# Graph layer: count blocks of six, eight or ten destinations, the own part loaded during the last product stage, the one-tile chunk last

**Profiler page.** How to read it: one execution, slowest core, us unless ns; L and a number is a source line. 1 busy time by engine, 2 the same in 40 slices (tenths; PEclk the granted TensorE clock), 3 DMA queues, 4 the chain that set the end, 5 groups by cost and what they waited for, 6 DMA issues and landing times.

```text
span 1289.1 us, 25628 instructions
## 1 busy us (share of the span) xinstructions
PE 1081.3 (84%) x7395; PEld 730.5 (57%) x7395; DVE 947.3 (73%) x2611; ACT 603.7 (47%) x1305; POOL 912.1 (71%) x923
## 2 busy tenths in 40 slices
PE   4775057789898899899899989889999999979987
PEld 3554023367676666566666656566666666656644
DVE  7988678867767488788588888857788767463275
ACT  6885573434343455565265655635566534000032
POOL 4788647777777777677777767777777777757345
PEclk9776579999999999899999989999999999989978
DMA  6355542256666655555655545465555557876543
GB/s 208 119 200 236 208 144 59 59 140 181 183 183 178 177 156 154 139 150 147 175 154 155 151 130 156 132 185 143 150 139 151 144 142 215 206 187 171 158 87 122
DMA packets 92303, 202.15 MB, mean 157 GB/s; under 512 B 29010, under 2 KB 41504, under 8 KB 90219
## 3 DMA queue, kind: packets, MB, share of 16 engines
q1 hardware_dynamic: 66692, 143.40, 36.5%
q0 software_dynamic: 25472, 57.11, 18.3%
HBM read 168.21 MB, written 32.22 MB: 155 GB/s over the span
## 4 chain that ended last, share of the span: by engine, by line
PE 40%; POOL 21%; DVE 13%; issue 12%; DMA 7%; ACT 5%; DVEq 1%; SPq 0%; POOLq 0%; ACTq 0%
PE ps L1534 17%; POOL q L757 17%; PE ps L1515 9%; PE ps L1487 8%; DMA q<-node_table,src_g 5%; PE ps L1490 2%; ACT hot_b L891 2%; POOL big L745 2%; PE ps L1539 1%; DVE q L1201 1%; POOL big L734 1%; DVE big L1192 1%; ACT hot_b L894 1%; DVE mask L1167 1%; DVE big L1179 1%
## 5 line engine op out<-in xcount | busy, mean ns | idle before, releaser
L757 POOL DMA_INDIRECT q<-node_table,src_g x796 | 772.8, 971 | 283.6 <-issue 217.0
L1534 PE MATMUL ps<-big,q 128*128 128x298 bf16 (+2 forms) x2940 | 468.6, 299 | 0.4 <-ACT sstage L902 0.4
L891 ACT ACTIVATE hot_b<-iota_b,q 128x128 bf16<-128x128 bf16 x847 | 269.7, 389 | 381.8 <-PE ps L1515 381.5
L1515 PE MATMUL ps<-q,hot_b 128*128 128x490 bf16 (+1 forms) x847 | 240.0, 378 | 92.3 <-DVE q L1201 30.4
L1534 PEld LDWEIGHTS ps<-big,q 128*128 128x128 bf16 x2940 | 266.8, 99 | 84.9 <-issue 2.9
L1487 PE MATMUL ps<-mask,q 128*128 128x96 f32 x1592 | 252.7, 282 | 48.2 <-DVE mask L1167 47.0
L1201 DVE TENSOR_SCALAR q<-iota_a,q 128x490 bf16<-128x490 f16 (+1 forms) x847 | 264.6, 360 | 24.1 <-issue 12.8
L1192 DVE TENSOR_TENSOR big<-big,ps 128x490 f32 (+1 forms) x358 | 232.3, 649 | 45.1 <-PE ps L1515 44.2
L1487 PEld LDWEIGHTS ps<-mask,q 128*128 128x128 f32 x1592 | 216.1, 193 | 80.5 <-DVE mask L1167 68.1
L1167 DVE TENSOR_TENSOR mask<-eq,q 128x192 f32<-128x192 bf16 x398 | 141.8, 356 | 131.1 <-DMA q<-node_table,src_g 91.4
L1515 PEld LDWEIGHTS ps<-q,hot_b 128*128 128x128 bf16 x847 | 70.9, 97 | 201.1 <-DVE big L1192 69.5
(11 more groups left out here) (145 smaller groups left out, 756.4 us busy)
## 6 DMA issues: line engine op xcount, KB each, us to landing
q<-product_parts SPq DMA_DIRECT2D x245, 388.0 KB
product_parts<-big SPq DMA_DIRECT2D x12, 1552.0 KB, 5.2
q<-node_table,src_g POOLq DMA_INDIRECT x796
node_table<-big SPq DMA_DIRECT2D x12, 280.0 KB, 3.2
own_part<-big SPq DMA_DIRECT2D x12, 256.0 KB, 3.3
out_dram<-q SPq DMA_DIRECT2D x12, 256.0 KB, 2.2
dense_columns<-q SPq DMA_DIRECT2D x3, 596.0 KB
big<-dense_columns SPq DMA_DIRECT2D x3, 596.0 KB, 5.9
```

The lines of the kernel that those rows point to most:

```text
L757: pool.indirect_dma_start(out=ring[:, t % R, :], out_offset=None, in_=table, in_offset=bass.IndirectOffsetOnAxis(ap=src_g[:, t:t + 1], axi ...
L891: last = nc.scalar.activation(hot_b[:, b % 2, i, :], iota_b[:, :], ACT.Abs, bias=nkey_b[:, t:t + 1])
L1515: nc.tensor.matmul(ps[:, 1 + c.number % 2, 0:n], hot_b[:, ct // HB % 2, ct % HB, :], hot_a[:, ct % HA, 0:n], start=(t == 0), stop=(t == c. ...
L1534: last = nc.tensor.matmul(ps[:, 3 + m, 0:n], c[:, LEAD + P * (MIX * part + m):LEAD + P * (MIX * part + m + 1)], counts[k % 2][:, a, c0:c1] ...
```

**Old kernel.**

| | before |
|---|---|
| median of 3 runs | 1283.65 us (1282.77 to 1287.54) |
| the profiled execution: its own time, its span | 1290.85 us, 1289.1 us |
| granted TensorE clock, mean | 0.928 of full speed |
| busy: TensorE | 1081.3 us (84%) |
| busy: VectorE | 947.3 us (73%) |
| busy: GpSimd | 912.1 us (71%) |
| busy: ScalarE | 603.7 us (47%) |

**Computes.**

```python
h = relu(layernorm(x))
H = gelu(h @ W1.T + b1)
W_tar = gelu(H[src] @ WA.T) @ WB.T                      # 4 weights per edge
cross = H[src][:, :, None] * W_tar[:, None, :]
agg = gelu(segment_sum(cross, dst))
out_edge = einsum('ehm,em->eh', agg[dst], W_tar)
agg_node = segment_sum(out_edge, dst) / max(count(dst), 1)
out = x + gelu(concat([agg_node, H])) @ W2.T + b2
```

**Patch.** Count blocks are six destinations wide for chunks 0, 1 and 5, eight for chunk 2, and ten as before for 3 and 4 (before: ten, eight for chunk 5). A group has four edge tiles in chunk 0 and two in chunk 1 (before six and three). The groups are 411 in place of 358, the edge tiles 848 in place of 847. Gather groups and count groups of chunk 0 are dealt out anew over the stages. The nodes' own part (49 tiles of 64 KB) is loaded in three pieces in slots 18, 28 and 39 of stage 5; before, it was loaded in five pieces in the output part. The output part's chunk of one tile, (48, 49), comes after (0, 4). Left out of the diff: the branch for other inputs also waits for the own part and loads it again.

```diff
@@ -24,10 +24,10 @@
 EDGE = [0, 100, 400, 698, 996, 1294, 1536]
 K = len(EDGE) - 1
 WIDE = [EDGE[k + 1] - EDGE[k] for k in range(K)]
-FROM = [0, 191, 388, 516, 617, 705]
+FROM = [0, 190, 388, 516, 617, 705]
 TO = [204, 404, 528, 630, 717, 781]
-GSZ = [6, 3, 2, 2, 2, 1]
-CWS = [10, 10, 10, 10, 10, 8]
+GSZ = [4, 2, 2, 2, 2, 1]
+CWS = [6, 6, 8, 10, 10, 6]
 CW = max(CWS)
 S = K - 1
 LOWEST = EDGE[2]
...
@@ -74,8 +74,8 @@
 WROWS = MIX * SPL
 
 PRE = 30
-GATHERS = [36, 62, 80, 82, 84, 54]
-LOW_GROUPS = [0, 0, 16, 14, 4, 0]
+GATHERS = [36, 54, 78, 80, 82, 68]
+LOW_GROUPS = [0, 0, 24, 22, 5, 0]
 assert sum(GATHERS) == NG and len(GATHERS) == S + 1 and DT * P == D0
 assert sum(LOW_GROUPS) == GROUPS[0] and len(LOW_GROUPS) == S + 1
...
@@ -408,7 +408,8 @@
         own_ready = sem("own_ready")
         own_added = sem("own_added")
         own_stored = sem("own_stored")
-        OWN = [(12, 20), (20, 40), (4, 12), (40, NT), (0, 4)]
+        OWN = [(0, 16), (16, 32), (32, NT)]
+        OWN_AT = [18, 28, 39]
         own_loaded = [sem(f"own_loaded{i}") for i in range(len(OWN))]
 
         gathered = [sem(f"gathered{i}") for i in range(R)]
...
@@ -483,7 +484,7 @@
         def x_part(c):
             return next(i for i in range(XP) if 4 * c < XQ[i + 1])
 
-        ETILES = [(a, a + 4) for a in (12, 16, 20, 24, 28, 32, 36, 4, 8)] + [(40, 44), (44, 48), (48, NT), (0, 4)]
+        ETILES = [(a, a + 4) for a in (12, 16, 20, 24, 28, 32, 36, 4, 8)] + [(40, 44), (44, 48), (0, 4), (48, NT)]
         NE = len(ETILES)
         FIRST_LATE = 9
         GELU = [c for c in range(NE) if ETILES[c][0] >= DT]
...
@@ -585,6 +586,15 @@
                     sp.wait_ge(evacuated, EV * (s - 1))
                     sp.dma_start(dense_d[:, :, EDGE[k]:EDGE[k + 1]], stage[:, :, 0:WIDE[k]]).then_inc(dense_stored, 16)
                     sp.dma_start(sums_d[:, EDGE[k]:EDGE[k + 1]], sstage[:, 0:WIDE[k]]).then_inc(dense_stored, 16)
+                if s == S and a in OWN_AT:
+                    i = OWN_AT.index(a)
+                    o0, o1 = OWN[i]
+                    freed = -(-o1 * D // (PITCH[1] // 2))
+                    assert freed + CB <= a
+                    sp.wait_ge(own_stored, 16 * NCH)
+                    sp.wait_ge(most_ready, NAB)
+                    sp.wait_ge(unit_done, NT * (S - 1) + freed)
+                    sp.dma_start(x_own[:, o0:o1, :], own[:, o0:o1, :]).then_inc(own_loaded[i], 16)
                 if s == S and a == 9:
                     sp.wait_ge(dense_stored, 32 * (S - 1))
                     sp.dma_start(w2a_sb, w2t[:, 0, :]).then_inc(ld_w2a, 16)
...
@@ -643,20 +655,15 @@
                              parts_e.rearrange("p m s a -> p (m s) a")).then_inc(general_stored, 16)
                 sp.wait_ge(general_stored, 64)
                 sp.dma_start(weights_e, weights_d[:, SPLIT:CUT]).then_inc(general_loaded, 16)
-                sp.wait_ge(general_loaded, 80)
+                sp.dma_start(x_own, own).then_inc(general_loaded, 16)
+                sp.wait_ge(general_loaded, 96)
             sp.wait_ge(unit_done, S * NT)
-            sp.wait_ge(own_stored, 16 * NCH)
-
-            def load_own(i):
-                a = slice(*OWN[i])
-                sp.dma_start(x_own[:, a, :], own[:, a, :]).then_inc(own_loaded[i], 16)
 
             def store_out(c):
                 a0, a1 = ETILES[c]
                 sp.wait_ge(res_ready, c + 1)
                 sp.dma_start(out[:, a0:a1, :], res[:, c % 2, 0:a1 - a0, :]).then_inc(res_stored[c % 2], 16)
 
-            load_own(0)
             sp.wait_ge(added, NG)
             sp.dma_start(sums_d[:, CUT:NN], acc[0:NP, MIX, CUT - D0:NN - D0]).then_inc(late_sums_stored, 16)
             sp.wait_ge(evacuated, EV * (S - 1) + EV_LAST)
...
@@ -665,7 +672,6 @@
             for cols_l, nodes, _ in LATE:
                 sp.dma_start(sums_l[:, :, cols_l], sums_d[:, nodes].rearrange("r (p a) -> p r a", p=P))\
                     .then_inc(late_sums_loaded, 16)
-            load_own(1)
             store_out(0)
             sp.wait_ge(late_weights_ready, 1)
             for cols_l, nodes, _ in LATE:
...
@@ -676,10 +682,7 @@
             sp.wait_ge(late_weights_stored, 32)
             for _, nodes, at_l in LATE:
                 sp.dma_start(weights_l[:, at_l], weights_d[:, nodes]).then_inc(late_weights_loaded, 16)
-            load_own(2)
             store_out(3)
-            load_own(3)
-            load_own(4)
             for c in range(4, NE):
                 store_out(c)
             sp.wait_ge(res_stored[0], 16 * ((NE + 1) // 2))
...
@@ -1239,6 +1242,11 @@
                     lk, hk = (r[:, GROUP0[k]:GROUP0[k] + GROUPS[k]] for r in (low, high))
                     link(nc.vector.scalar_tensor_tensor(lk, hk, float(EDGE[k + 1] - 1), lk, ALU.min, ALU.subtract))
                 chained()
+                for k in range(K):
+                    if CWS[k] < CW:
+                        lk = low[:, GROUP0[k]:GROUP0[k] + GROUPS[k]]
+                        link(nc.vector.tensor_scalar_add(lk, lk, float(CW - CWS[k])))
+                chained()
                 link(nc.vector.tensor_reduce(marks[:, 0:1], low[:, 0:GROUP0[K - 2]], axis=AX.X, op=ALU.max))
                 link(nc.vector.tensor_reduce(marks[:, 1:2], low[:, GROUP0[K - 2]:CGG], axis=AX.X, op=ALU.max))
                 chained()
...
@@ -1319,7 +1327,7 @@
             v.wait_ge(most_loaded, 16)
             link(nc.vector.tensor_reduce(marks[:, 6:7], most_r, axis=AX.X, op=ALU.max))
             chained()
-            for m, least in enumerate((CWS[K - 1], CW, W, 1, 1, EXACT, EXACT)):
+            for m, least in enumerate((CW, CW, W, 1, 1, EXACT, EXACT)):
                 link(nc.vector.tensor_scalar(marks[:, m:m + 1], marks[:, m:m + 1], float(least), None, ALU.is_ge))
             chained()
             nc.vector.tensor_reduce(flag[:, :], marks[:, 0:7], axis=AX.X, op=ALU.max).then_inc(flag_ready, 1)
...
@@ -1571,7 +1581,7 @@
                 if c >= 2:
                     b = c - 2
                     a0, a1 = ETILES[b]
-                    pe.wait_ge(own_loaded[next(i for i, (o0, o1) in enumerate(OWN) if o0 <= a0 < o1)], 16)
+                    pe.wait_ge(own_loaded[next(i for i, (o0, o1) in enumerate(OWN) if o0 <= a0 and a1 <= o1)], 16)
                     if b == 0:
                         pe.wait_ge(evacuated, EV * (S - 1) + EV_LAST)
                     if b >= 2:
```

More of the change, by code:

```diff
@@ L626, in _ @@
                 sp.wait_ge(ga_ready, NGELU)
+                for i in range(len(OWN)):
+                    sp.wait_ge(own_loaded[i], 16)
                 sp.dma_start(src_a, src_e).then_inc(ld_general, 16)
@@ L785, in _ @@
                 general_path(pool, step)
-                pool.wait_ge(general_loaded, 80)
+                pool.wait_ge(general_loaded, 96)
             for c in range(NE):
@@ L965, in _ @@
                     nc.scalar.activation(acc_g[:, m, 0:CUT], acc_g[:, m, 0:CUT], ACT.Gelu).then_inc(general_gelu, 1)
-                act.wait_ge(general_loaded, 80)
+                act.wait_ge(general_loaded, 96)
             act.wait_ge(added, NG)
@@ L1331, in _ @@
                 v.wait_ge(ga_ready, NGELU)
+                for i in range(len(OWN)):
+                    v.wait_ge(own_loaded[i], 16)
                 v.wait_ge(added, NG)
@@ L1398, in _ @@
                 make_weights(sums_e, parts_e, general_weights, general_link, general_chained)
-                v.wait_ge(general_loaded, 80)
+                v.wait_ge(general_loaded, 96)
             for c in range(NE + 1):
@@ L1549, in _ @@
                 general_path(pe, step)
-                pe.wait_ge(general_loaded, 80)
+                pe.wait_ge(general_loaded, 96)
             pe.wait_ge(early_weights_loaded, 16)
```

**Outcome.** Run time went down by 1.1%.

The changed kernel takes 1271.54 us (median of 4 runs, 1269.35 to 1273.44), the kernel before 1283.76 us beside it; the ratio is 0.9887 (95% interval 0.9864 to 0.9910). The change is faster by 12 us, about a third of the 38 us forecast, and its time lies 3.5 us above the range. The gain is clear of the noise but under 2%, which counts as the same time; the prediction had given that a chance of 0.07.

A forecast was written before the change was run, and what follows sets the result against it. The prediction took TensorE, with GpSimd's gathers close behind, to pace stages 1 to 5. It took 27 us off the stages and 11 off the output part, 38 us less in sum, for 1246 us, range 1228 to 1268.

The forecast's parts named there:

- 27 us for the stages: Stages 1 to 5: 9, 11, 8 and 14 us off stages 2, 3, 4 and 1, about 15 more in stage 5.
- 11 for the output part: Output part: some 8 us less from the output store and 3 us less from the short last chunk.
- The gathers, close behind TensorE, become the floor of the stages: Stages 2 and 4: gathers keep them from falling under 194 us from 216 and 204 us from 214.
- Stage 1 loses 14 us, stage 5 grows by 15: Stage 1 loses 16 gathers and 14 us; stage 5 gets 28 gathers more and grows by about 15 us.
- The count products save up to 58 us of TensorE: Stages 0 and 2 to 4: 407,600 columns cut to 305,000 save TensorE about 58 us at most.
- Without the loads of the own part the output store on the chain takes 8 us less: Output part: a 10.50 us output store stands beside the own part's loads; without them some 8 us less.
- The one-tile chunk at the end brings 3 us: End of the output part: the short last chunk cuts closing products, additions and store by 3 us.

**Why the prediction was wrong in size.**

The direction was right, the size was not: 38 us forecast, 12 measured. The forecast had 27 us for the stages and 11 for the output part. The step that failed is the output part: it took 60.4 us before and 60.5 after in the traces. The stages gave 21.6 us there, 5 less than forecast. The other 9 us lie between the traces, which differ by 21.5 us, and the medians; no trace places them.

The main cause that the change as a whole brings so little is GpSimd's train of 796 gather calls, one behind the other. A call holds GpSimd for 0.97 us and 0.27 us pass before the next, which makes some 990 us before and after the change alike. The change took only the train's waits for TensorE from 64.9 to 45.1 us, and the traces' difference of 21.5 us is that train (18.5 us shorter, 1.9 us earlier) and 1 us more. With only one gather call for each group of two, before and after the change, the change brings 35.7 us (1238.1 to 1202.4) in place of 12: by the medians the train hid two thirds of the gain, by the traces (31.8 and 21.5 us) one third.

- **The gathers, close behind TensorE, become the floor of the stages.** Right as a mechanism: stages 2 to 4 shrank by 11, 12 and 11 us (9, 11 and 8 forecast), to within 4 us of their gathers' time in stage 2 and 1 us in stage 4. The stages' lengths that the floors were set against were slightly off: by the trace stages 2 and 3 end at 633.6 and 848.8 us, where the rows of before were cut at 640 and 854, so stage 2 took 209.2 us and not 216, and stage 4 217.8 and not 214.
- **Stage 1 loses 14 us, stage 5 grows by 15.** Wrong by stage: stages 0 and 1 ended 22 us earlier, stage 5 grew by 34. The prediction had priced 28 more gathers at 35 us and then took less than half, because stage 5 took 160 us for gathers of 134. That was no slack which more gathers could fill: most of it is the stretch between the last gather and the end of the stage, and it stayed (22.4 us before, 21.2 after). With the gathers alone dealt out as before, stage 5 takes 164 us in place of 197, the earlier stages end 36 us later, and the time hardly moves (1268.8 against 1271.5 us). For the sum the errors mostly cancel, by luck: 27 us forecast for the stages, 21.6 in the traces. One train should have been summed once, not floor by floor.
- **The count products save up to 58 us of TensorE.** 38 measured. The term was sized by columns alone; a product has a part that does not shrink (276 ns for 490 columns before, 214 ns for 294 after). The forecast did not rest on it, as it took the gathers' floors.
- **Without the loads of the own part the output store on the chain takes 8 us less.** This step failed. The store took 11.90 us without them and 10.50 with them. The reading of the trace was wrong at the start: in the kernel before, one load was issued at 1234.41 us and landed some 6 us later, the next was issued at 1259.25 us, and the store stood between them, from 1248.75 to 1259.25 us. In both kernels it is issued 1.75 us behind the store of the late weights, 39 KB in packets of mostly under 512 B (of 3,440 packets in the 15 us around it 3,160 are, at 40 GB/s). That this is what it waits behind is read from the order in the queue; no run left the late weights out. The Trainium skill, "DMA: Bandwidth & Descriptors", section "Why small descriptors are slow (HBM only)", puts a fixed cost on every packet. The trace agrees with that in kind, with 9.6 and 12.3 us to landing for 12 and 27 KB; how much of it is the packets' cost no run separates. With the loads alone put back into the output part the kernel took 1264.3 us, not more than the 1271.5 with them early.
- **The one-tile chunk at the end brings 3 us.** The piece behind the last mixing products did get shorter in this pair of traces, 17.8 in place of 20.3 us from 1249.79 and 1268.85 us to the ends. But 1.4 us went to the longer store and 1.1 us to products behind it, so the output part took 60.5 us as before. Over all traces the output part took 56.8 to 60.7 us in the three executions with its old form and 55.2 to 60.5 us in the four with the new one. So a gain of a few us is neither shown nor excluded, and one of 11 us is not there.
- What is left between the traces' 21.5 us and the medians' 12 goes with scatter between executions: the profiled one of the kernel before took 1290.85 us, its timed ones 1281.1 to 1291.2. Where those microseconds lie in a shorter execution the one trace of before cannot tell. In the four timed executions of the changed kernel the longer ones have the lower mean granted clock (0.926 at 1269.35 us down to 0.920 at 1273.44); whether the clock is the cause was not tested. Nor was the kernel run with the narrower blocks as its only change.

What busy shares hide: by busy time TensorE (84%) led and GpSimd had 71%. The Trainium skill, "Perfetto Trace Analysis", section "Identifying the Most-Contended Engine", takes occupancy as the measure for GpSimd. Here the trace differs: from first to last gather GpSimd was 94% taken (772.8 us of calls and 217.0 us between them, of 1054.6), because the gap between two calls counts as idle. The prediction had added the gaps.

**What to carry to other kernels.**

Before pricing a saving on the busiest engine, look for a serial train on another one, add its gaps to its busy time, and compare the sum with the stretch from its first to its last instruction: while the train runs, the saving is bounded by the train's own waits for the engine that gets faster. Work moved between stages of such a train moves its time and does not shorten it. A slow transfer on the chain is put down to the transfers that share its queue only after looking at when each was in flight and at its packet sizes.

**What the runs showed of the hardware.**

- A gather call costs GpSimd nearly the same for 64 rows as for 128 (927 to 935 ns against 966 to 971 on average), so fewer calls help more than shorter ones: with half the calls the kernels before and after took 47 and 69 us less, with half the rows 17 and 29.
- The same products of the output part ran at two levels of TensorE's clock in different executions. After the 11 us in which the chain waits for the store, the granted clock was 0.53 (near 1.2 GHz) in the kernel after, in a stretch of 10.7 us (columns: bounds and length, busy us and instructions of PE, PEld, DVE, ACT and POOL, granted clock, DMA share, GB/s):

```profile
1239.10:1249.80 10.70, 9.93 (x28) 5.62 (x28) 2.96 (x4) 3.94 (x7) 4.28 (x2) 0.53 0.22 78
```

- and 1.00 (2.4 GHz) in the same place of the kernel with the gathers dealt out as before, where two products took 1.10 us in place of 2.04 (its chain, start, us, what):

```profile
1242.05 1.10 PE ps L1589 x2
1243.14 0.89 PE ps L1593 x8
1244.04 0.55 PE ps L1578 x2
```

In the 6.0 us ahead of it TensorE had been busy for 2.7 us in the first and, in 5.8 us, for 5.0 us in the second. The two executions' output parts differ by 5 us (60.5 and 55.2). Two more fit: the kernel before had 0.64 in this place and an output part of 60.4 us, the changed kernel with the loads of the own part put back 1.00 and 55.6 us. What decides on the level was not tested.
